# Weights of the first feed-forward network laid out in long runs, its first down projection taken abreast, its state stage one slot later, and its last slice in one stationary of 112

**Profile.** One profiled execution on the slowest core, in us unless ns is written; L12 is line 12 of the kernel. 1 busy time (PEld: TensorE's weight loads), 2 busy tenths in 40 slices (PEclk: granted clock), 3 DMA queues, 4 the chain that ended last, 5 costly groups with the idle time before them and its releaser, 6 DMA issues.

```text
span 2075.6 us, 34868 instructions; the slowest of 8 cores (2058.2 to 2075.6 us)
## 1 busy us (share of the span) xinstructions
PE 1916.7 (92%) x11554; PEld 1130.0 (54%) x11554; DVE 1215.2 (59%) x1881; ACT 685.4 (33%) x1534; POOL 474.7 (23%) x915
## 2 busy tenths in 40 slices
PE   2559998999999999999999899999999999999998
PEld 1436666656766677666777344444444444444443
DVE  3124545447777777777775466555556565555563
ACT  2113545542222222222221244333344443333342
POOL 3001111113344334443441011111111111111110
PEclk9779999999999999999999999999999999999999
DMA  9995665854354444444341864333333344433322
GB/s 168 133 162 125 192 156 157 198 153 104 114 142 121 125 100 131 136 127 131 105 120 53 221 140 92 92 92 87 81 76 78 91 92 92 92 92 79 77 73 68
DMA packets 311346, 242.11 MB, mean 117 GB/s; under 512 B 238848, under 2 KB 260352, under 8 KB 311040
## 3 DMA queue, kind: packets, MB, share of 16 engines
q1 hardware_dynamic: 266816, 146.83, 29.6%
q0 software_dynamic: 25920, 59.49, 13.6%
q10 hardware_dynamic: 18432, 33.56, 6.1%
HBM read 149.36 MB, written 50.33 MB: 96 GB/s over the span
## 4 chain that ended last, share of the span: by engine, by line
PE 62%; DMA 16%; DVE 7%; issue 5%; POOL 5%; ACT 2%; another core or an unknown queue 2%; SPq 1%; ACTq 0%; DVEq 0%; POOLq 0%
PE psO L781 21%; PE psG L766 16%; PE psG L700 14%; PE psBU L766 5%; PE psO L715 4%; DMA UT<-R 4%; DMA TQ<-f2T 2%; DMA TQ<-f1T 2%; DMA w3sb<-w3T 2%; DMA f1h<-TO 2%; PE psBU L668 2%; PE psO L680 1%; DMA xqh<-R 1%; DVE SM L805 1%
## 5 line engine op out<-in xcount | busy, mean ns | idle before, releaser
L781 PE MATMUL psO<-f2q,HQT 128*128 128x512 fp8e4 x2048 | 448.9, 380 | 2.3 <-DMA HQT<-HQ 2.3
L700 PE MATMUL psG<-ZT,w1sb 128*128 128x256 bf16 (+1 forms) x2816 | 373.5, 277 | 48.0 <-DMA w3sb<-w3T 30.3
L700 PE MATMUL psG<-ZT,w3sb 128*128 128x256 bf16 (+1 forms) x2816 | 369.2, 275 | 0.0
L766 PE MATMUL psG<-f1q,XQT 128*128 128x512 fp8e4 x1536 | 347.6, 383 | 11.5 <-DVE PRE L1009 9.7
L715 PE MATMUL psO<-w2sb,GV 128*128 128x512 bf16 (+1 forms) x1408 | 321.5, 382 | 20.7 <-DMA w2sb<-w2T 20.7
L781 PEld LDWEIGHTS psO<-f2q,HQT 128*128 128x128 bf16 x2048 | 200.5, 98 | 245.7 <-issue 5.1
L700 PEld LDWEIGHTS psG<-ZT,w1sb 128*128 128x128 bf16 (+1 forms) x2816 | 275.5, 99 | 100.7 <-issue 59.7
L641 ACT ACTIVATE H<-PRE 128x512 f16<-128x512 f32 x256 | 161.0, 629 | 475.7 <-DVE PRE L1009 474.1
L700 PEld LDWEIGHTS psG<-ZT,w3sb 128*128 128x128 bf16 (+1 forms) x2816 | 278.6, 99 | 33.8
L571 ACT ACTIVATE GS<-psG 128x256 bf16<-128x256 f32 x352 | 133.8, 381 | 490.0 <-PE psG L700 484.2
L868 DVE TENSOR_TENSOR GV<-GS,psG 128x256 bf16<-128x256 bf16 x352 | 146.1, 417 | 224.4 <-ACT GS L571 223.0
(11 more groups left out here) (86 smaller groups left out, 1454.8 us busy)
## 6 DMA issues: line engine op xcount, KB each, us to landing
X<-x SPq DMA_DIRECT2D x32, 512.0 KB, 4.5
TQ<-f1T ACTq DMA_DIRECT2D x64, 256.0 KB, 4.1
xoh<-X SPq DMA_DIRECT2D x32, 512.0 KB, 4.1
TQ<-f2T ACTq DMA_DIRECT2D x64, 256.0 KB, 4.3
TQ<-f1T POOLq DMA_DIRECT2D x64, 256.0 KB, 3.9
TQ<-f2T POOLq DMA_DIRECT2D x64, 256.0 KB, 3.7
XO<-xoh SPq DMA_DIRECT2D x32, 512.0 KB, 3.6
out<-XO SPq DMA_DIRECT2D x32, 512.0 KB, 3.2
```

The costliest lines, as they stand in the source:

```text
L700: mm = e.matmul(psG[n % 3][0:fsz, k * TT:(k + 1) * TT], w[:, c, off:off + fsz], ZT[:, c, :], start=(c == 0), stop=(c == NC - 1))
L766: mm = e.matmul(PS6[n % 4][:], XQT[i % 3][:, c, :], f1q[:, c, g * 512:(g + 1) * 512], start=(c == 0), stop=(c == NC - 1))
L781: mm = e.matmul(psO[i % 2][:, h * 512:(h + 1) * 512], HQT[i % 2][:, fc, :], f2q[:, fc, h * 512:(h + 1) * 512], start=(fc == 0), stop=(fc = ...
```

**Timings so far.**

| | before |
|---|---|
| median of 3 runs | 2078.96 us (2075.62 to 2208.32) |
| profiled execution, its own time | 2077.1 us |
| its span (slowest core, core 2) | 2075.6 us |
| spans of the eight cores | 2058.2 to 2075.6 us |
| TensorE busy | 1916.7 us, 92% |
| VectorE busy | 1215.2 us, 59% |
| ScalarE busy | 685.4 us, 33% |
| GpSimd busy | 474.7 us, 23% |

**Task.**

```python
# layer 1: state-space mixing, then a gated feed-forward network (D = 1024, 256 states, F1 = 2736)
x = layernorm(x0)
u = rmsnorm(x, ssm_norm_w)
h[t] = sigmoid(log_lambda) * h[t-1] + (u @ B_w.T)[t]
x = x + h @ C_w.T + D_skip * u
z = rmsnorm(x, ffn_norm_w)
x = x0 + x + (silu(z @ w1.T) * (z @ w3.T)) @ w2.T
# layer 2: ternary weights, 8-bit activations (F2 = 4096), x = layernorm(x) ahead of it
q = lambda w: clip(round(w / mean|w|), -1, 1) * mean|w|      # weight_quant
h = gelu(act_quant(rmsnorm(layernorm(x))) @ q(fw1).T + b1)
out = x + layernorm(x) + act_quant(rmsnorm(h)) @ q(fw2).T + b2
```

**Patch.**

- `w13` holds w1 and w3 group by group, each partition's share of a group in one run, and the host lays out one DRAM tensor for each group in the same order, so that one DMA loads a group. The groups are of 2, 3, 4, 4, 4 and 5 slices instead of 6, 6, 6 and 4. w2 comes in four groups, each also one run in a partition.
- The first group is issued once the two X blocks have landed, and no longer waits for B_w.
- The last 48 columns of w1 and w3 lie in one stationary of 112 columns (48 of w1, 16 of zeros, 48 of w3): 8 matmuls into one half of the bank instead of 16 into two.
- In tile 0 the down projection goes slice by slice over all four accumulators (`down_0`).
- `bu`, the scan, `hs`, `y`, `add_y` and half of the squares come one slice later.
- The statistics of the second output block are taken after the product of slice 0 of the next tile; `add_out` is cut in two for it.
- At the end of layer 1 the first transposed input and the biases of layer 2 are issued ahead of its weights.

```diff
-GROUPS = [(0, 6), (6, 12), (12, 18), (18, 22)]
+GROUPS = [(0, 2), (2, 5), (5, 9), (9, 13), (13, 17), (17, 22)]
+GROUP2 = [(0, 6), (6, 12), (12, 17), (17, 22)]
+TAIL = 112
+def group_cols(g):
+    return sum(FSL[fs][1] for fs in range(*GROUPS[g]) if fs < NF - 1)
+def group_base(g):
+    return sum(2 * NC * group_cols(k) for k in range(g))
+def group_size(g):
+    return 2 * NC * group_cols(g) + (NC * TAIL if g == LAST else 0)
...
-    w1sb = sbA(s1, "w1sb", [128, NC, F1], BF16)
-    w3sb = sbA(s1, "w3sb", [128, NC, F1], BF16)
+    w13 = sbA(s1, "w13", [128, group_base(LAST) + group_size(LAST)], BF16)
...
-    TERN = (2, 6, 9, 14, 16, 17)
+    TERN = (2, 6, 9, 14, 15, 17)
...  # sync_prog
                 q.wait_ge(d_ts[1], 16 * (NPC // 2))
+                turn_xq(0)
+                e.dma_start(out=B1T[:], in_=brow(b1d, F2)).then_inc(d_b, 16)
+                e.dma_start(out=B2T[:], in_=brow(b2d, D)).then_inc(d_b, 16)
                 for g in range(8):
                     e.dma_start(out=f1q[:, :, g * 512:(g + 1) * 512],
...
-        for i in range(2):
-            turn_xq(i)
-        e.dma_start(out=B1T[:], in_=brow(b1d, F2)).then_inc(d_b, 16)
-        e.dma_start(out=B2T[:], in_=brow(b2d, D)).then_inc(d_b, 16)
+        turn_xq(1)
...  # pool_prog
-            for w, wT in ((w1sb, w1T), (w3sb, w3T)):
-                e.dma_start(out=w[:, :, c0:c1], in_=rearr(wT)[:, :, c0:c1]).then_inc(d_wg[g], 16)
+            n = group_size(g)
+            e.dma_start(out=w13[:, group_base(g):group_base(g) + n],
+                        in_=w13T[g]).then_inc(d_wg[g], 16)
...
-        q.wait_ge(d_bw, 16)
+        group(0)
         e.dma_start(out=cwsb[:], in_=rearr(cwT)).then_inc(d_cw, 16)
-        group(0)
-        group(1)
         for b in range(2):
             stats_a(0, b)
-        group(2)
-        group(3)
+        for g in range(1, 4):
+            group(g)
         for b in range(2):
             stats_z(0, b)
-        for h in range(2):
-            e.dma_start(out=w2sb[:, 11 * h:11 * (h + 1), :],
-                        in_=rearr(w2T)[:, 11 * h:11 * (h + 1), :]).then_inc(d_w2[h], 16)
+        for g in range(4, len(GROUPS)):
+            group(g)
+        for h, (f0, f1) in enumerate(GROUP2):
+            e.dma_start(out=w2sb[:, f0:f1, :].rearrange("p c n -> p (c n)"),
+                        in_=w2T[h]).then_inc(d_w2[h], 16)
...  # pe_prog, gate_val
-            for k, w in enumerate((w1sb, w3sb)):
+            if fs == NF - 1:
                 for c in range(NC):
-                    mm = e.matmul(psG[n % 3][0:fsz, k * TT:(k + 1) * TT], w[:, c, off:off + fsz],
+                    at = group_base(g) + 2 * NC * group_cols(g) + c * TAIL
+                    mm = e.matmul(psG[n % 3][0:TAIL, 0:TT], w13[:, at:at + TAIL], ZT[:, c, :],
+                                  start=(c == 0), stop=(c == NC - 1))
+                mm.then_inc(p_val, 1)
+                return
...
+        def down_0():
+            for b in range(2):
+                q.wait_ge(v_w3, 2 + b + 1)
+            for fs in range(NF):
+                fsz = FSL[fs][1]
+                for h, (f0, f1) in enumerate(GROUP2):
+                    if fs == f0:
+                        q.wait_ge(d_w2[h], 16)
+                q.wait_ge(v_gv, fs + 1)
+                for b in range(2):
+                    for h in range(2):
+                        mm = e.matmul(psO[b][:, h * 512:(h + 1) * 512],
+                                      GV[0:fsz, fs, b * 128:(b + 1) * 128],
+                                      w2sb[0:fsz, fs, h * 512:(h + 1) * 512],
+                                      start=(fs == 0), stop=(fs == NF - 1))
+                    if fs == NF - 1:
+                        mm.then_inc(p_o, 1)
...
-                if not last and fs == 14:
+                if not last and fs == 15:
                     bu(t + 1)
-                if not last and fs in (17, 18):
-                    y(t + 1, fs - 17)
+                if not last and fs in (18, 19):
+                    y(t + 1, fs - 18)
...  # dve_prog
+            val = psG[n % 3][64:TAIL, 0:TT] if fs == NF - 1 else psG[n % 3][:, TT:2 * TT]
...
+                if t and fs == 0:
+                    stats_out(t - 1, 1)
...
-                if fs == 15:
+                if fs == 16:
                     scan(t + 1)
-                if fs in (18, 19):
-                    add_y(t + 1, fs - 18)
-                if fs == 20:
+                if fs in (19, 20):
+                    add_y(t + 1, fs - 19)
+                if fs == 21:
                     skip_x(t + 1, 0)
```

More of the change, by code:

```diff
@@ L32, with group_of @@
 NTQ = 4
+def group_of(fs):
+    return [g for g, (f0, f1) in enumerate(GROUPS) if f0 <= fs < f1][0]
+def group_cols(g):
[3 more added lines that the diff above has]
+TAIL = 112
+LAST = len(GROUPS) - 1
+def group_size(g):
+    return 2 * NC * group_cols(g) + (NC * TAIL if g == LAST else 0)
 class Waits:
@@ L60, in build @@
     cwT = dram("cwT", [NST, D], F32, "ExternalInput").ap()
-    w1T = dram("w1T", [D, F1], F32, "ExternalInput").ap()
-    w3T = dram("w3T", [D, F1], F32, "ExternalInput").ap()
-    w2T = dram("w2T", [NF * 128, D], F32, "ExternalInput").ap()
+    w13T = [dram("w13T%d" % g, [128, group_size(g)], F32, "ExternalInput").ap()
+            for g in range(len(GROUPS))]
+    w2T = [dram("w2T%d" % h, [128, (f1 - f0) * D], F32, "ExternalInput").ap()
+           for h, (f0, f1) in enumerate(GROUP2)]
     dsk = dram("dsk", [1, D], F32, "ExternalInput")
@@ L115, in build @@
     TO = [sbA(s1, "TO%d" % i, [128, 512], FP8) for i in range(2)]
-    SUMS = sbA(s1, "SUMS", [128, NPC], F32)
     SM = sbA(s1, "SM", [128, 112], F32)
@@ L133, in build @@
     ONES = TQ[0]
+    SUMS = TO[0][:].bitcast(F32)
     IDB = TM[:].bitcast(BF16)[:, 0:128]
@@ L171, in build @@
     d_cw = sem("d_cw")
-    d_wg = [sem("d_wg%d" % g) for g in range(4)]
-    d_w2 = [sem("d_w2%d" % h) for h in range(2)]
+    d_wg = [sem("d_wg%d" % g) for g in range(len(GROUPS))]
+    d_w2 = [sem("d_w2%d" % h) for h in range(len(GROUP2))]
     d_x = [sem("d_x%d" % s) for s in range(4)]
@@ L255, in store_xq, with turn_xq @@
             e.dma_start(out=rows(xqh, 2 * t + b), in_=R[b][:]).then_inc(d_xq[b], 16)
+        def turn_xq(i):
+            q.wait_ge(d_xq[i % 2], 16 * (i // 2 + 1))
+            if i >= 3:
+                q.wait_ge(p_m6, 8 * (i - 2))
+            e.dma_start_transpose(out=XQT[i % 3][:], in_=rows(xqh, i)).then_inc(d_xqt[i % 3], 16)
         def turn_u(t, b):
@@ L266, in turn_z @@
                                   in_=R[b][:]).then_inc(d_zt, 16)
-        load_x(0, 0)
+        for b in range(2):
+            load_x(0, b)
         for dst, src in ((SNWC[:], snwc), (LLS[:], ll)):
             e.dma_start(out=dst, in_=src).then_inc(d_small, 16)
-        load_x(0, 1)
         e.dma_start(out=X[:, 2:4, :], in_=rearr(bwT)).then_inc(d_bw, 16)
@@ L298, in sync_prog @@
                     turn_z(t + 1, b)
[L300 to L304, removed]
         def load_xo(i):
@@ L354, in group @@
         def group(g):
-            f0, f1 = GROUPS[g]
-            c0, c1 = f0 * 128, min(f1 * 128, F1)
-            for w, wT in ((w1sb, w1T), (w3sb, w3T)):
-                e.dma_start(out=w[:, :, c0:c1], in_=rearr(wT)[:, :, c0:c1]).then_inc(d_wg[g], 16)
+            n = group_size(g)
+            e.dma_start(out=w13[:, group_base(g):group_base(g) + n],
+                        in_=w13T[g]).then_inc(d_wg[g], 16)
         def stats_a(t, b):
@@ L431, in pool_prog @@
         e.memset(NEGH[:], -0.5).then_inc(g_set, 1)
-        e.memset(SUMS[:], 0.0).then_inc(g_set, 1)
+        e.memset(SUMS, 0.0).then_inc(g_set, 1)
         e.memset(NEG1[:], -1.0).then_inc(g_set, 1)
@@ L474, in pool_prog @@
                     stats_a(t + 1, 1)
-                if not last and fs == 19:
+                if not last and fs == 20:
                     stats_z(t + 1, 0)
@@ L613, in act_prog @@
                 silu(t, fs)
-                if fs not in (2, 8, 11, 16, 19, 21):
+                if fs not in (2, 8, 11, 17, 20, 21):
                     abs_pieces(t, 1)
@@ L621, in act_prog @@
                     u(t + 1, 1)
-                if not last and fs == 16:
+                if not last and fs == 17:
                     hs(t + 1)
-                if not last and fs == 19:
+                if not last and fs == 20:
                     square(t + 1, 0)
@@ L687, in gate_val @@
             off, fsz = FSL[fs]
+            g = group_of(fs)
             if t == 0:
-                for g in range(4):
-                    if fs == GROUPS[g][0]:
-                        q.wait_ge(d_wg[g], 32)
+                q.wait_ge(d_wg[group_of(fs)], 16)
             if t:
@@ L697, in gate_val @@
                 q.wait_ge(v_gv, n - 2)
-            for k, w in enumerate((w1sb, w3sb)):
+            if fs == NF - 1:
                 for c in range(NC):
-                    mm = e.matmul(psG[n % 3][0:fsz, k * TT:(k + 1) * TT], w[:, c, off:off + fsz],
```

(51 more changed lines are left out.)

**Estimate beforehand.** TensorE was taken to set layer 1's pace from tile 1 on, waiting for weights in the first 180 us. Gains of 29, 13.5, 16 and 2 us sum to 60, a few returning as waits: 2022 us, range 2003 to 2042.

**Effect.** Run time went down by 1.3%.

The changed kernel took 2044.8 us (median of 4 runs, 2042.63 to 2046.92); the kernel before, run beside it, 2077.29 us (median of 4, 2059.5 to 2208.32). Some executions, whatever the kernel, are slow, at a lower granted clock on some cores and some 70 to 200 us longer (here the 2208.32), and the ratios, and the medians of the experiments, are of the others. The ratio is 0.9874, with a 95% interval of 0.9835 to 0.9913: faster by 1.3%, which is under 2%, and the time lies outside the range of 2003 to 2042 us. The spans of the eight cores are 2027.5 to 2041.1 us (before: 2058.2 to 2075.6 us).

The account below looks back on a forecast made before the run.

Parts of the forecast that it names:

- The start: First 180 us, where TensorE waits for weights: 29 us gained, from abreast 14, the weight stream 12 and the earlier first group 3.
- The stream of weights in long runs: Load of w1 and w3 at the start: a cost per row that long runs mostly remove, counted as 12 us.
- The down projection abreast: Tile 0: only 20 matmuls, 4.9 us, instead of 77, 18.8 us, stand behind w2's last landing; about 14 us gained.
- Tiles 1 to 15: Later tiles of layer 1: 13.5 us from the shared stationary and 16 us from the state stage one slice later.
- The moved state stage: B_w's waits for the transposed input, 24.7 us in 14 tiles: one slice more removes 16 us.
- The last slice in one stationary: Each later tile: 8 matmuls fewer, 0.90 us from one group to the next, 13.5 us over 15 tiles.
- "a few" us: Part of the 60 us returning as waits for VectorE's product, now 17.5 us, its work unchanged and its tile shorter.
- The layer boundary: End of layer 1: biases ahead of weights remove some of the 5.75 us wait but delay those weights; 2 us gained.
- The way named as the strongest to no change: Stream limited by bytes, and transposed z pushed behind the down projection: about 2080 us; within 2% had chance 0.22.
- the transposed z behind the shorter down projection: Layer 1 tiles: the later state stage pushes transposed z back, costing 2 us in each of 15 tiles.
- The bound by bytes: Weight stream at the start: its rate is a limit of bytes, not rows; part of the no-change case, about 2080 us.

**Why the prediction was wrong.**

The kernel was forecast at 2022 us, 57 us faster, and took 2044.8 us. The direction held, the size did not: the slowest core gained 34.5 us, 15.4 at the start and 19.1 in tiles 1 to 15. The largest part of the gain is the state stage moved by one slice: with that alone put back the kernel took 2069.5 us, 24.7 us more, and kept only 0.4% over the kernel before. What kept the gain from the forecast are two waits. TensorE stood for 40 us at the start for two transposes that had to take turns with long packets of weights, and in tiles 5 to 14 it waited for VectorE, which itself waited for stores. With the packets cut short tile 1 began 20.0 us sooner, and with one more buffer for the stores tiles 5 to 14 took 21.6 us less.

**The start, forecast at 29 us, gave 15.4.** Its three terms were each wrong, and a fourth was missing.

- *The stream of weights in long runs* was put at 12 us, plus 3 us for its earlier begin. That was too little: the weights were through at about 125 us instead of 159.5, some 34 us sooner. What of this is the longer run and what the earlier begin (first load issued at 8.1 us instead of 17.0) or fewer loads was not tried apart; between 40 and 110 us the load moved 172 GB/s instead of 133.
- *Missing was the transpose of u*, the state stage's input, put at nothing. The two DMA transposes of tile 1's u run beside the stream. A DMA engine takes packets of the two queues in turn: in 30 us of the changed kernel, 507 packets of weights and 507 of transposes. The Trainium skill, on the page "DMA: Bandwidth & Descriptors", section "Queues, rings and completion order", says that each engine goes round its queues at packet granularity; the trace agrees, with 507 against 507, though it does not show whether what the page and the profile each call a packet is the same. A packet of weights grew from 0.9 KB on average (1.45 MB in 1658 packets, before) to 10 KB, so the transposes landed only as the stream ended: up to 57 us after issue instead of 22, and TensorE stood still for 40 us. With the runs cut to 2 KB written and all else as changed, a transpose took 21 us, tile 1 began at 143.8 instead of 163.8 us, and the kernel took 2033 us. So the weights came 34 us sooner and the queue's turns took back some 20 us at the start.
- *The down projection abreast*, slice by slice over all four accumulators, was put at 14 us, from the 18.8 us that stood behind the last landing of w2. It gained nothing: w2 had landed some 18 us before the down projection began at 143.8 us, since everything waited for u. With the plain down projection put back tile 1 began at 163.0 us. Abreast even costs inside tile 1, which took 66.8 us with it and 61.0 us without; both output blocks are done at the same time, so the first block's add, store, load and statistics fall into tile 1, which is the likely reason. The term was real only where nothing else held TensorE: with short runs of weights, abreast began tile 1 10.1 us sooner than the plain down projection did, and tiles 1 to 4 gave 8.6 us of that back (in the fastest of five executions). The step that failed was to take the path of the kernel before as fixed: a term read behind one wait was added to a term that removes that wait, and the next wait on the path, for u, was not looked for.

**Tiles 1 to 15, forecast at 29.5 us (13.5 for the last slice, 16 for the moved stage), gave 19.1 on the slowest core, 14.4 in the mean of the cores.**

- *The moved state stage* was right. Against the kernel before the waits for u fell by 13.0 us in the mean of the cores and by 16 on the slowest, as forecast. Put back in the changed kernel, it cost more, 20.7 us in tiles 1 to 14: the waits for u rose by 20.6 us, those for VectorE's product fell by 4.9 us, and the granted clock of those tiles, which fell after such waits, was 0.984 instead of 0.993, about 7.9 us by estimate.
- *The last slice in one stationary* saves 0.88 us of matmuls a tile, as forecast, but with 16 matmuls in its place tiles 5 to 14 took only 4.0 us more instead of 8.7 (one execution). TensorE was no longer what set those tiles. VectorE ends a tile with seven ternary pieces through two buffers; the last waited up to 2.9 us for its store and ran into the next tile, ahead of the product that frees TensorE's PSUM bank. Here the step that failed is the size put on this wait: the forecast allowed "a few" us, on the ground that VectorE's work is unchanged, and did not look at its stores. That wait cost 21.6 us: with a third buffer tiles 5 to 14 took 618.1 us instead of 639.7, a tile fell to TensorE's own work of 61.0 us, and the kernel took 2025.4 us.
- Tiles 1 to 4 gained nothing (267.7 and 268.7 us), although the last slice and the moved stage act there too. The waits account for it: those for u stayed (7.6 and 7.2 us; with the stage put back, 13.1), those for the product grew by 2.3 us and the one for the threshold of the ternary weights, in tile 4, by 2.6 us, which uses up the 3.5 us of the last slice. Abreast is one reason for the longer waits (3.1 us over the four tiles); why the wait for the threshold grew was not tried by itself.

**The layer boundary, forecast at 2 us, gave nothing.** From the end of the last down projection of layer 1 to the end of the first of layer 2, 59.1 us passed before and after on the slowest core. Two waits went, of 1.78 us for the first transposed input and of 3.98 us for a biased product; the other for a biased product stayed at 5.4 us, and one of 6.7 us for the transposed h came on top.

The way named as the strongest to no change, the transposed z behind the shorter down projection, did not come: TensorE's list of waits shows none for it after tile 0. The bound by bytes was wrong too: the stream's rate rose. Nor did the sum of that way, 2079 - 29 + 30, follow from its condition: without the 15 us of the stream some 45 us of the forecast's 60 would be left, not 29.

What stays open: how the 34 us of the stream divide, why the threshold comes later, and why tiles 1 to 4 took 3.6 us more with short runs of weights, where tile 1 began 20 us sooner (with the plain down projection a tile 1 that began 9 us sooner did not lengthen them: 263.7 and 265.6 us). The statistics taken after slice 0 and the new order at the layer boundary were not put back by themselves.

**What to carry to other kernels.**

In this kernel long packets on one DMA queue lengthened each turn that small packets on another queue waited for: before laying bulk loads out in long runs, look for transposes that run beside them on the critical path, and cap the run (with 2 KB written the weights were through at 138 us here, with 8 to 18 KB at 125, and 159.5 before). A term of a forecast that is read behind a wait must be read again on the path without that wait. When TensorE's work per tile shrinks, look at which engine ends the tile last; where that engine waits for its stores, try one more buffer before counting the matmuls as time.

**What the runs showed of the hardware that was not expected.**

The turns between the two queues count packets and not bytes: 507 and 507 in 30 us, when one kind has 10 KB and the other 256 B. The issuing engine pays too. SyncE's queue in the changed kernel (start us, us, operation):

```profile
68.86 53.95 SPq L288 DMA_TRANSPOSE UT<-R  x2
```

The two transpose instructions stood on SyncE for 54 us, until 122.8 us, when the stream was nearly through; in the kernel before the two took 11.6 us. The next issue on that queue stands at 146.47 us, so whether anything was held up behind them is not shown.
